# Order of the last layer's stages on TensorE and VectorE in a four-layer graph network

**Trace summary.** The page is one execution under the profiler, slowest core; times in us unless marked ns, Lnnn a source line. Parts: engine busy times, 40 slices in busy tenths (PEclk is TensorE's granted clock), DMA queues, the critical chain, the costliest instruction groups (busy, mean ns, idle before and its releaser), DMA issues.

```text
span 1103.0 us, 24512 instructions
## 1 busy us (share of the span) xinstructions
PE 933.6 (85%) x6145; PEld 587.8 (53%) x6145; DVE 826.2 (75%) x2605; ACT 461.6 (42%) x1035; POOL 587.4 (53%) x763
## 2 busy tenths in 40 slices
PE   3788888799957877777768959999999999999995
PEld 2466665355535655565554645555555555555553
DVE  8988888733577767778875686768777777877876
ACT  2577777201115445444420133444444444444441
POOL 6533333000017777777730046777777777777770
PEclk9677777799979889998888968999999999999997
DMA  3000000700011111111117045545445455444541
GB/s 65 1 1 0 0 0 0 291 1 1 1 30 22 27 26 26 27 27 27 26 19 257 16 110 148 114 101 106 106 102 107 101 105 106 103 100 106 105 95 33
DMA packets 145110, 72.80 MB, mean 66 GB/s; under 512 B 111917, under 2 KB 136698, under 8 KB 144922
## 3 DMA queue, kind: packets, MB, share of 16 engines
q1 hardware_dynamic: 127224, 54.98, 19.1%
q0 software_dynamic: 16448, 16.88, 9.3%
q10 hardware_dynamic: 1378, 0.22, 0.1%
HBM read 59.66 MB, written 12.35 MB: 65 GB/s over the span
## 4 chain that ended last, share of the span: by engine, by line
PE 42%; POOL 16%; DVE 16%; issue 14%; ACT 6%; DMA 3%; DVEq 2%; ACTq 1%; POOLq 0%; SPq 0%
POOL pair L1221 12%; PE seg L1628 12%; PE seg L1755 6%; PE big L1791 5%; ACT A L1345 5%; POOL A L1221 4%; PE big L1781 3%; PE seg L1802 3%; PE seg L1823 3%; PE big L1552 3%; DMA A<-table,idx 2%; PE seg L1812 1%; PE big L1792 1%; PE seg L1566 1%; DVE A L2020 1%
## 5 line engine op out<-in xcount | busy, mean ns | idle before, releaser
L1221 POOL DMA_INDIRECT A<-table,idx x338 | 322.1, 953 | 119.4 <-issue 108.1
L1221 POOL DMA_INDIRECT pair<-table,idx x176 | 177.2, 1007 | 68.1 <-issue 68.1
L1345 ACT CAST A<-big 128x500 f32 x208 | 125.4, 603 | 48.1 <-PE big L1557 24.4
L1755 PE MATMUL seg<-A 128*128 128x384 f16 (+1 forms) x624 | 121.4, 338 | 10.9 <-DVE A L1982 8.2
L1472 ACT ACTIVATE A<-big,A 128x512 f32<-128x512 f32 x104 | 71.5, 688 | 93.0 <-PE big L1792 92.6
L1791 PE MATMUL big<-A 128*128 128x512 f32 x208 | 110.0, 610 | 0.0
L1466 ACT COPY A<-big 128x512 f32<-128x512 f32 x104 | 60.8, 584 | 115.1 <-PE big L1781 113.5
L1755 PEld LDWEIGHTS seg<-A 128*128 128x128 f16 x624 | 57.3, 99 | 90.1 <-issue 38.0
L1658 PE MATMUL big<-A 128*128 128x300 bf16 x480 | 94.9, 346 | 5.7 <-DVE A L1905 5.3
L1406 ACT ACTIVATE pair<-pair,wcol 128x64 f32<-128x64 f32 x176 | 46.8, 336 | 111.4 <-DMA pair<-table,idx 111.3
L1270 POOL COPY cur<-pair 128x24 bf16 x100 | 39.7, 440 | 95.5 <-PE seg L1566 95.5
(11 more groups left out here) (307 smaller groups left out, 1800.8 us busy)
## 6 DMA issues: line engine op xcount, KB each, us to landing
A<-in_edge_attr_dram SPq DMA_DIRECT2D x103, 128.0 KB
A<-drel_flat SPq DMA_DIRECT2D x104, 126.0 KB
spilled_adjacency<-A SPq DMA_DIRECT2D x1, 7074.0 KB, 22.0
A<-spilled_adjacency SPq DMA_DIRECT2D x6, 1152.0 KB, 11.7
A<-table,idx POOLq DMA_INDIRECT x338
A<-pr_table SPq DMA_DIRECT2D x104, 31.5 KB
pair<-table,idx POOLq DMA_INDIRECT x176
A<-low_flat SPq DMA_DIRECT2D x78, 32.0 KB
```

The source lines that it names most:

```text
L1221: pool.indirect_dma_start(out=row(q, j), out_offset=None, in_=table, in_offset=bass.IndirectOffsetOnAxis(ap=idx[:, q, j:j + 1], axis=0)).t ...
L1345: nc.scalar.copy(A[:, :, bass.ds(bases[k], PW)], big[:, k % 4, 0:PC].rearrange("p (s d) -> p s d", d=PW)).then_inc(window_kept, 1)
L1755: op = nc.tensor.matmul(made[:, 0:held.shape[2] * D], hot_low[:, u, m, :], held[:, k, :, :], start=(m == 0 and k == 0), stop=(m == 3 and k ...
```

**Starting point.**

| | before |
|---|---|
| median of 3 runs (lowest, highest) | 1107.35 us (1106.84, 1107.75) |
| the profiled execution's own time | 1104.89 us |
| its span in the profile | 1103.0 us |
| TensorE matmul busy | 933.6 us (85%) |
| VectorE busy | 826.2 us (75%) |
| ScalarE busy | 461.6 us (42%) |
| GpSimd busy | 587.4 us (53%) |
| GpSimd's gathers of the last layer (L1221, into A) | 338, 953 ns each |

**Reference program.**

```python
def _L3_gnn_ref(nodes, edges, senders, receivers, ...):
    x = jnp.concatenate([nodes[senders], nodes[receivers], edges], axis=-1)
    h = jax.nn.relu(x @ msg_W1 + msg_b1)            # 192 -> 128
    messages = jax.nn.relu(h @ msg_W2 + msg_b2)     # 128 -> 64
    agg = jax.ops.segment_sum(messages, receivers, num_segments=nodes.shape[0])
    y = jax.nn.relu(jnp.concatenate([nodes, agg], axis=-1) @ node_W1 + node_b1)
    y = y @ node_W2 + node_b2
    # layer norm of y over the features, with scale and offset
    return nodes + y
```

**Modification.** Three edits. In TensorE's list `turn_messages` moves from behind `hidden_sums` to directly behind `make_rows`; its lag stays 4. `make_rows` waits for `picked` of the group of made rows before it, instead of `rows_chosen`, except for q = 2, where the bank also holds a node's result that is read later. In VectorE's list `choose_rows` moves ahead of `add_windows`.

```diff
@@ make_rows
                 pe.wait_ge(senders_ready, it * NM + (u + NM + 1))
-                pe.wait_ge(rows_chosen, it * NM + (u + 1))
+                if q - 1 == 1:
+                    pe.wait_ge(rows_chosen, it * NM + (u + 1))
+                elif not (isinstance(it, int) and it * NM + u == 0):
+                    pe.wait_ge(ev("picked"), it * NM + u)
                 if nodes_done(it, q, 1):
@@ on_tensor
-            steps(pe, [(0, make_rows), (1, turn_rows), (0, node_hidden), (6, window_sums), (2, hidden_sums), (4, turn_messages), (3, message_sums)])
+            steps(pe, [(0, make_rows), (4, turn_messages), (1, turn_rows), (0, node_hidden), (6, window_sums), (2, hidden_sums), (3, message_sums)])
@@ on_vector
             steps(dve, [(1, receivers), (5, message), (0, senders), (4, plain_hots), (0, node_norm),
-                        (7, add_windows),
-                        (0, choose_rows)],
+                        (0, choose_rows),
+                        (7, add_windows)],
                   between)
```

**Effect.** About level: a run takes 0.29% more time than it did.

The changed kernel takes 1110.59 us (median of 25 runs, 1106.49 to 1114.02), the kernel before, in the same measurement, 1107.15 us (26 runs, 1104.20 to 1109.75). The ratio is 1.0029, 95% interval 1.0019 to 1.0039: 3.2 us slower, between 2.1 and 4.3.

What follows compares the result with a forecast made beforehand. The prediction took GpSimd issuing row gathers as the bound and the loop's length as unchanged. Drain terms of 1.6 + 0.4 - 0.3 = 1.7 us on top of the kernel before gave 1109.0 us, range 1106.3 to 1111.2.

Steps and rivals of the forecast that it cites:

- the sum: Drain behind the last gather: 1.6 us for later hidden sums + 0.4 for the last pair - 0.3 given back = 1.7 us.
- GpSimd's gathers bound the loop: Last layer's loop: 288 gathers of 951 ns plus 0.30 us idle each fill it; time freed elsewhere becomes waiting for gathers.
- The drain costs latency: Behind the last gather: the messages' turn waits for ScalarE, hidden sums start 1.6 us later, final window sums add 0.4 us.
- The give-back by TensorE's earlier arrival: Drain behind the last gather: TensorE arriving earlier gives back 0.2 to 0.3 us, entered as 0.3 us.
- I expect the loop to keep its length: The loop, paced by GpSimd's gathers, was to stay as long as before, with nothing changed at its start.
- The way to the other side: Last layer's gathers 10 ns shorter each beside VectorE's shifted work: some 3 us, 1104 us; faster by over 0.2% had chance 0.07.

**Why the prediction was right, and what it missed.**

The prediction was 1109.0 us in a range of 1106.3 to 1111.2, with no measurable change as the likeliest case (0.59) and slower by over 0.2% at 0.34. Measured were 1110.59 us against 1107.15 us, ratio 1.0029 (1.0019 to 1.0039): inside the range, but the less likely of the two cases. That it lies inside owes as much to the width of the range as to the argument: of the two costs found, the sum held one.

The main cause of the outcome: the edits free TensorE and VectorE in a loop whose pace GpSimd's gathers set, so they win nothing there. They cost in two places. Behind the loop TensorE turns the messages too early and stands still for ScalarE: 1.55 us in the trace from the last turn of rows to the last window sums, and 1.9 us in time (0.8 to 3.1) when the order behind the loop alone was changed. In the loop VectorE's 0.5 us compare, which builds the one-hots, now falls on the start of more gathers and holds them up: with TensorE's order behind the loop put back the changed kernel still took 2.0 us more than the kernel before (0.9 to 3.1). With the compares left out of the loop, the stretch of gathers behind the first two iterations was as long in both kernels within 0.6 us.

- **GpSimd's gathers bound the loop: right.** Behind the first two iterations its idle time stayed 0.30 us before each gather with the order changed in any way. No kernel with an edit in the loop gained anything: the shorter wait and the choice ahead of the additions alone gave a ratio of 1.0023. The freed time came back as TensorE's idle time for gathers (9.6 us to 14.9 us ahead of the row transposes, between 700 and 1060 us) and as VectorE's for made rows (37.5 to 66.4 us).
- **The drain costs latency: right.** The sum said 1.6 us for hidden sums that start behind the turn, 0.4 us for the last window sums, less 0.3 us. The last hidden sums came 4.88 us behind the last turn of rows and not 3.61, that is 1.3 us later, and the last window sums 1.55 us later in all, against 2.0. The give-back by TensorE's earlier arrival was 0.44 us in one execution of the changed kernel and about none in the other: counted from the last gather's start, the last window sums came at 14.8 and 15.2 us, against 13.5 to 13.7 us in three executions of the kernel before. So the term with its give-back is 1.1 to 1.7 us in the traces and 1.9 us by the times of the drain alone; the forecast was 1.7.
- **"I expect the loop to keep its length": this step failed.** It took the length of a gather, 951 ns on average, as a constant. That average is made of gathers of 945 ns and some long ones, and the longest in the loop are made by VectorE's compare. Over five profiles of loops with at least one edit in them the 338 gathers took 429.9 to 431.9 us from first to last; over four profiles of the old loop, 426.9 to 428.6 us. A gather that starts while the compare is running, with at least 0.13 us of it left, ends about 0.82 us after the compare, in all 162 cases of eleven profiles. With the compares left out of the loop, the longest gather between 740 and 1076 us fell from 1.40 to 1.06 us in the changed kernel.
- **The way to the other side named the right kind of mechanism with the wrong sign.** It said that VectorE's work might lie differently beside the gathers and shorten them by 10 ns each; they grew, from 951 to 964 ns between 700 and 1060 us. Nothing in the argument gave the sign, and it was given no term in the sum. With 2 us for it the prediction would have been 1111 us.
- The mechanism bears on the Trainium skill, page "SBUF — State Buffer", section "Who interferes with whom". It says that VectorE's tensor_tensor with both inputs in SBUF contends with GpSimd instructions that read SBUF, and that whoever starts first blocks the other. The traces agree for a compare that starts first: begun 0.1 us ahead of a gather it makes it 1.22 us long. They don't agree for a gather that starts first: a compare begun 0.37 us into one isn't held up but takes its usual 0.49 us. Nor does the section's further remark, that a tensor_tensor wasn't seen to stall a DMA whose descriptors GpSimd makes, hold for these indirect gathers; here the measurement decides. That a shared port is what they contend for is the page's account; the runs here show only the timing.

What stays open: why the compare lands on gathers' starts more often in each of the three edited loops. VectorE's list repeats with every iteration of 13 gathers, so a small shift of it can repeat in iteration after iteration, but no run set the shift by itself. That the compare as such, and not the rest of VectorE's timing, makes the long gathers rests on the match of their ends and on the two kernels without it. The size of the loop's term is also known only to about 1 us.

**What to carry to other kernels.**

Where one engine issues work back to back with a constant gap, everything freed elsewhere turns into waiting for it; ask only what could lengthen its instructions, and look at their longest ones, not at their mean. An order of stages that costs TensorE nothing in a full loop can be bad behind it: there each engine runs out of other work, and an early stage that waits holds up everything listed after it; give the drain its own order. With differences of 2 us in 1100, compare stretches of several profiles, since one profile of each put the loop's share at 3.8 us, where the times say about 2.

**What the runs showed of the hardware.**

- A VectorE tensor_tensor of 128x336 with both inputs in SBUF lengthens an indirect gather on GpSimd that starts under it, to up to 1.29 us instead of 0.94. Begun in the gather's first 0.1 us, it did so in 24 of 45 cases, to up to 1.41 us; begun 0.11 to 0.17 us into it, it cost up to 0.13 us; begun 0.18 to 0.74 us into it, nothing. The tensor_tensor's own duration is 0.49 to 0.53 us in all of these cases.
- Nearly nine in ten gathers take 940 to 955 ns in either kernel, and 0.30 us lie between one and the next, whatever the order of the other engines.
- The granted clock of the closing products differs between the profiles. The first of them took 1.98 us in the changed kernel, and 1.13 us with the moved turn alone; in the changed kernel the stretch from 1096 to 1100 us had a granted clock of 0.65, in the kernel before the one from 1090 to 1094 us had 0.50 (1.2 of 2.4 GHz). Two stretches of the changed kernel, then the same two with the other two edits alone (us; busy us of TensorE's products and weight loads, VectorE, ScalarE, GpSimd; granted clock, DMA share, GB/s):

```profile
1092.00:1096.00 4.00, 2.47 (x20) 2.33 (x20) 1.08 (x3) 0.45 (x1) 0.00 (x0) 1.00 0.00 0
1096.00:1100.00 4.00, 2.29 (x5) 0.58 (x4) 3.35 (x4) 0.69 (x1) 0.00 (x0) 0.65 0.01 4
```
```profile
1092.00:1096.00 4.00, 2.48 (x19) 1.90 (x18) 1.61 (x5) 0.69 (x1) 0.00 (x0) 1.00 0.00 0
1096.00:1100.00 4.00, 2.29 (x13) 1.31 (x12) 2.93 (x4) 0.69 (x1) 0.00 (x0) 1.00 0.02 6
```

In both the clock stood at full speed until 1096 us, and TensorE was busy for 2.47 and 2.48 of the 4 us before; then it fell in one and not in the other. From the last turn of rows to the end these profiles took 26.1 and 23.0 us; 1.5 us of the difference lies ahead of the last window sums, the rest behind them. So the clock moves single profiles by 1 to 2 us and is part of why a single pair of profiles isn't enough.
